# One core, a two-layer graph network: straight programs with constant waits, and a row ring released in two portions

**Trace summary.** How to read it: one execution, slowest core, us unless ns; L and a number is a source line. 1 busy time by engine, 2 the same in 40 slices (tenths; PEclk the granted TensorE clock), 3 DMA queues, 4 the chain that set the end, 5 groups by cost and what they waited for, 6 DMA issues and landing times.

```text
span 4381.2 us, 92081 instructions
## 1 busy us (share of the span) xinstructions
PE 3117.4 (71%) x18203; PEld 2519.7 (58%) x18203; DVE 2490.9 (57%) x8082; ACT 1578.7 (36%) x2332; POOL 3108.9 (71%) x3276
## 2 busy tenths in 40 slices
PE   4689888888888888888645665655656656666656
PEld 3578777777777777777434444544544444444442
DVE  3366655665665665665745555555555555555556
ACT  2355544444444544544432222222222222222214
POOL 3777777777777777777477777777777777777740
PEclk9799999999999999999865655556555666555557
DMA  5655555555555555545133333333333333333310
GB/s 120 185 161 172 163 158 149 164 157 152 167 152 154 168 148 164 162 144 169 40 98 86 79 87 79 79 87 79 79 87 79 87 79 79 87 80 79 87 33 30
DMA packets 409473, 505.06 MB, mean 115 GB/s; under 512 B 101159, under 2 KB 330081, under 8 KB 409118
## 3 DMA queue, kind: packets, MB, share of 16 engines
q1 hardware_dynamic: 301598, 284.83, 20.8%
q0 software_dynamic: 104832, 216.49, 20.4%
q10 hardware_dynamic: 2690, 0.73, 0.1%
HBM read 486.41 MB, written 15.26 MB: 115 GB/s over the span
## 4 chain that ended last, share of the span: by engine, by line
POOL 42%; PE 22%; issue 19%; DVE 6%; DMA 6%; DVEq 3%; ACT 1%; SPq 1%; ACTq 0%; POOLq 0%
POOL G L472 42%; PE bank L864 4%; PE bank L753 3%; PE bank L775 3%; PE bank L760 3%; PE bank L754 3%; DMA G<-x_tab,srcT 2%; DMA G<-q_tab,srcT 2%; PE bank L766 1%; DVEq L248 1%; DVE Z L1129 1%; DVE accT L1008 1%; PE bank L834 1%; DVE Z L998 1%; DVEq L203 1%
## 5 line engine op out<-in xcount | busy, mean ns | idle before, releaser
L472 POOL DMA_INDIRECT G<-q_tab,srcT x1612 | 1529.6, 949 | 511.0 <-issue 483.5
L472 POOL DMA_INDIRECT G<-x_tab,srcT x1612 | 1524.7, 946 | 495.9 <-issue 477.0
L864 PE MATMUL bank<-Z,G 128*128 128x128 f32 x3224 | 904.9, 435 | 303.9 <-DVE Z L1129 284.8
L864 PEld LDWEIGHTS bank<-Z,G 128*128 128x128 f32 x3224 | 725.6, 295 | 447.8 <-issue 346.8
L1008 DVE TENSOR_TENSOR accT<-accT,bank 128x128 f32 x1612 | 450.4, 279 | 731.2 <-PE bank L775 571.6
L1129 DVE TENSOR_SCALAR Z<-iota,relS,evr 128x128 f32<-128x128 f32 x1612 | 579.4, 366 | 426.5 <-issue 265.3
L753 PE MATMUL bank<-ident,G 128*128 128x128 f32 x3224 | 648.3, 284 | 140.2 <-DMA G<-q_tab,srcT 94.1
L754 PE MATMUL bank<-Z 128*128 128x128 f32 x3224 | 641.3, 282 | 0.0
L753 PEld LDWEIGHTS bank<-ident,G 128*128 128x128 f32 x3224 | 507.9, 199 | 150.6 <-issue 150.0
L1137 DVE SCALAR_TENSOR_TENSOR Z<-Z,evr,bank 128x128 f32 x1612 | 554.3, 344 | 40.3 <-DVE Z L1137 26.3
L986 DVE TENSOR_TENSOR_SCAN Z<-Z,bank 128x512 f32<-128x512 bf16 x403 | 515.7, 1280 | 73.5 <-PE bank L760 56.7
(11 more groups left out here) (163 smaller groups left out, 2220.1 us busy)
## 6 DMA issues: line engine op xcount, KB each, us to landing
Z<-p_tab SPq DMA_DIRECT2D x1612, 64.0 KB
Z<-meta SPq DMA_DIRECT2D x62, 896.0 KB
Z<-meta SPq DMA_DIRECT2D x62, 832.0 KB
Z<-meta SPq DMA_DIRECT2D x62, 768.0 KB
G<-q_tab,srcT POOLq DMA_INDIRECT x1612
G<-x_tab,srcT POOLq DMA_INDIRECT x1612
Z<-ld_d SPq DMA_DIRECT2D x1612, 0.5 KB
x_tab<-X SPq DMA_DIRECT2D x13, 264.0 KB, 2.1
```

The costliest lines, as they stand in the source:

```text
L472: return pool.indirect_dma_start(to, None, of, bass.IndirectOffsetOnAxis(ap=srcT[:, t:t + 1], axis=0))
L864: nc.tensor.matmul(bank[u][:, 0:128], G[:, s * SC + j, 1:F + 1], EW[u], start=True, stop=True).then_inc(t_mm, 1)
```

**Starting point.**

| | us |
|---|---|
| median of 3 runs | 4385.76 (4382.97 to 4386.12) |
| the profiled execution's own time | 4382.92 |
| its span in the profile | 4381.2 |
| busy: TensorE / VectorE / ScalarE / GpSimd | 3117.4 / 2490.9 / 1578.7 / 3108.9 |
| first layer's gathers, first start to last start | 96.04 to 2115.78 |
| second layer's gathers, first start to last start | 2208.46 to 4223.23 |

**Computes.**

```python
def _L0_gnn_ref(x, edge_index, W1, b1, W2, b2, W3, b3):
    h = x @ W1 + b1
    h_i, h_j = h[dst], h[src]
    e = jnp.concatenate([h_i, h_j - h_i], axis=-1)
    m = jax.nn.relu(e @ W2 + b2)
    m = jax.nn.relu(m @ W3 + b3)
    return jax.nn.relu(jax.ops.segment_max(m, dst, num_segments=N_NODES))

def _L1_gnn_ref(node_feats, src, dst, ...):
    logit = (node_feats @ we_dst)[dst] + (node_feats @ we_src)[src] + be
    logit = jnp.where(logit >= 0, logit, NEG_SLOPE * logit)
    m = jax.ops.segment_max(logit, dst, num_segments=N)
    ev = jnp.exp(logit - m[dst])
    a = ev / jax.ops.segment_sum(ev, dst, num_segments=N)[dst]
    hv = node_feats @ w_proj + b_proj
    c = jax.ops.segment_sum(hv[src] * a[:, None], dst, num_segments=N)
    h = jax.nn.relu(jnp.concatenate([jax.nn.elu(c), node_feats], axis=1) @ w1 + b1)
    h = jax.nn.relu(h @ w2 + b2)
    return batch_norm(h, gamma, beta)       # mean and variance over the nodes

x = layernorm(x + L0(x)); x = layernorm(x + L1(x))
```

**Modification.** The first-layer and second-layer programs of SyncE, ScalarE, TensorE and VectorE are written out in full, without loops; every wait in them is against a constant. The helper `settle` (a semaphore release ahead of a wait) and some waits that others imply are gone from them, as are the copies into `endS` and `relS`; several buffers rotate by `k % 3` where they went by a function of g; VectorE's `ends` is split between other steps; and TensorE counts `z_ld` twice a half pass. GpSimd waits in the first layer at groups 0 and 7 of a pass alone: ahead of its groups 0 to 6 until TensorE has finished the same slots' groups 0 to 6 of the pass before, and ahead of 7 to 12 likewise. The diff is cut to its core.

```diff
-        def groups(eng, stages):
-            def a_pass(i, upto=GROUPS):
-                for g in range(upto):
-                    for k, f in stages:
-                        gg, ii = (g - k, i) if g >= k else (g - k + GROUPS, i - 1)
-                        if isinstance(i, int) and (ii < 0 or ii >= PASSES):
-                            continue
-                        f(ii * GROUPS + gg, gg, ii)
-            a_pass(0)
-            with eng.Fori(1, PASSES) as i:
-                a_pass(i)
-            a_pass(PASSES, max(k for k, _ in stages))
+        def groups(stages):
+            for step in range(K0 + max(k for k, _ in stages)):      # K0 = PASSES * GROUPS
+                for k, f in stages:
+                    if 0 <= step - k < K0:
+                        f(step - k, (step - k) % GROUPS)
...
             for k in range(PASSES * GROUPS):                         # GpSimd
                 g = k % GROUPS
-                after(pool, x_mm, k - GROUPS + 1)
+                if g in (0, 7):
+                    after(pool, x_mm, min(k + (6 if g == 0 else 5), K0 - 1) - GROUPS + 1)
                 for j in range(GT):
                     gather(G[:, g * GT + j, 0:F], q_tab[:, :], k * GT + j).then_inc(landed[g], 16)
...
                     if j % HC == 0:
                         after(pool, t_mm, (q - 2) * SC + j + HC)
-                        after(pool, z_mm, q - 1)
...
-            def pre(k, g, i):                                        # TensorE
+            def pre(k, g):
                 pe.wait_ge(landed[g], i * 64 + 64)
                 pe.wait_ge(win_in[g], i * 64 + 64)
                 pe.wait_ge(oh_ok, k + 1)
-                after(pe, relu_ok, used2(k, g))
...
-            def ends(k, g, i):                                       # VectorE
-                after(dve, o_mm, k - 1)
-                if g == 0:
-                    after(dve, eoh_ok, k * GT)
-                    v.tensor_copy(endS[:, 0, :], endT[:, ds(i * PASS, PASS)]).then_inc(ends_in, 1)
-                    dve.wait_ge(ends_in, i + 1)
-                for j in range(GT):
-                    c = g * GT + j
-                    v.tensor_scalar(EOH[ring(g)][:, j, :], iota_w, endS[:, 0, c:c + 1], None, ALU.is_equal).then_inc(eoh_ok, 1)
+            def ends(*tiles):
+                def f(k, g):
+                    for j in tiles:
+                        made = v.tensor_scalar(EOH[k % 3][:, j, :], iota_w, endT[:, k * GT + j:k * GT + j + 1], None, ALU.is_equal)
+                    if j == GT - 1:
+                        made.then_inc(eoh_ok, 1)
+                return f
...
-            groups(dve, [(6, add_up(0)), (2, scan), (6, add_up(1)), (4, ends), (6, add_up(2)), (6, add_up(3))])
+            groups([(6, add_up(0)), (2, scan), (6, add_up(1)), (4, ends(0)), (6, add_up(2)), (4, ends(1)), (6, add_up(3)), (4, ends(2, 3))])
...
-            second(0)
-            with dve.Fori(1, PASSES - 1) as i:
-                second(i)
-            second(PASSES - 1, last=True)
+            for q in range(2 * PASSES):
+                s = q % 2
+                softmax(q, s)
+                for j in range(3):
+                    weigh(q * SC + j, s, j)
+                for j in range(SC):
+                    t = q * SC + j
...
+                    sum_up(t, s, j, here[j % LD])
```

More of the change, by code:

```diff
@@ L34 @@
 NEG = -1.0e38
+K0 = PASSES * GROUPS
 assert TILES == PASS * PASSES == ROWS * COLS and PASS == GT * GROUPS
@@ L266, in by_block @@
             return a.rearrange("f (b q) -> f q b", b=SB)
[L268 to L273, removed]
         def stage(eng, unit, parity):
@@ L328, in _, with windows @@
             sp.wait_ge(list_tr, 3 * COLS)
[L331 to L334, removed]
+            def windows(k, g):
+                at = bases(mybir.EngineType.SP, k * GT, GT)
+                after(sp, x_mm, k - GROUPS + 1)
                 for j in range(GT):
@@ L340, in spread @@
                 after(sp, scan_ok, (i - 1) * GROUPS + b)
-                after(sp, dist_ok, (i - 1) * GROUPS + b)
-                settle(sp, "sp")
                 for k in range(2):
@@ L345, in spread @@
                                  meta[k:k + 1, ds(i * (PASS * T) + a * CH, (b - a) * CH)].broadcast_to([128, (b - a) * CH])).then_inc(bc_in[half], 16)
[L347 to L357, removed]
+            for k in range(K0):
+                i, g = divmod(k, GROUPS)
+                if g in (0, 7):
+                    spread(i, g // 7)
+                windows(k, g)
             def store_tab(h, p, w):
@@ L385, in load_group @@
                 after(sp, sq2_a, 2 * (q - 1))
-                settle(sp, "sp")
                 sp.dma_start(near[:, s, :], meta[0:1, ds(q * (SC * T), SC * T)].broadcast_to([128, SC * T])).then_inc(near_in[s], 16)
                 after(sp, dif_ok, q - 1)
-                settle(sp, "sp")
                 sp.dma_start(mts[s][0:SC], meta[1:4, ds(q * (SC * T), SC * T)].rearrange("k (t e) -> t k e", e=T)).then_inc(meta_in[s], 16)
[L392 to L396, removed]
+            for q in range(2 * PASSES):
+                load_group(q, q % 2)
             sp.wait_ge(sum_ok, TILES)
@@ L546, in _, with distance, one_hot, relu @@
             keep_list(endT, 2)
[L549 to L555, removed]
+            def distance(k, g):
+                if g in (0, 7):
+                    act.wait_ge(bc_in[g // 7], k // GROUPS * 32 + 32)
+                nc.scalar.activation(SQ[k % 3], bc[:, 0, g * CH:(g + 1) * CH], ACT.Square, bias=neg_p).then_inc(dist_ok, 1)
+            def one_hot(k, g):
                 act.wait_ge(dist_ok, k + 1)
-                after(act, x_mm, k - 1)
-                nc.scalar.activation(OH[ring(g)], SQ[ring(g)], ACT.Relu, bias=ones[:, 0:1], scale=-1.0).then_inc(oh_ok, 1)
-            def relu(k, g, i):
+                nc.scalar.activation(OH[k % 3], SQ[k % 3], ACT.Relu, bias=ones[:, 0:1], scale=-1.0).then_inc(oh_ok, 1)
+            def relu(k, g):
+                if k == 3:
+                    act.wait_ge(v_mm, 1)
                 act.wait_ge(x_mm, k + 1)
-                after(act, v_mm, k - 1)
-                nc.scalar.activation(M1[ring(g)], bank[g % 2][:, :], ACT.Relu).then_inc(relu_ok, 1)
-            def evac(k, g, i):
+                nc.scalar.activation(M1[k % 3], bank[k % 2][:, :], ACT.Relu).then_inc(relu_ok, 1)
+            def evac(k, g):
+                if k + 3 >= K0:
+                    act.wait_ge(o_mm, k - 2)
                 act.wait_ge(s_tr, k + 1)
-                after(act, o_mm, k - 1)
-                nc.scalar.copy(STs[ring(g)], bank[4 + g % 2][:, :]).then_inc(st_ok, 1)
-            groups(act, [(0, distance), (0, one_hot), (1, relu), (4, evac)])
+                nc.scalar.copy(STs[k % 3], bank[4 + k % 2][:, :]).then_inc(st_ok, 1)
+            groups([(0, distance), (0, one_hot), (1, relu), (4, evac)])
             act.wait_ge(acc_ok, TILES)
@@ L615, in near_hot @@
                 act.wait_ge(sq2_a, 2 * q + c + 1)
-                after(act, z_ld, (q - 1) * SC + (c + 1) * HC)
+                after(act, z_ld, 2 * (q - 1) + c + 1)
                 nc.scalar.activation(OH2[c], SQ2, ACT.Relu, bias=ones[:, 0:1], scale=-1.0).then_inc(oh2_ok, 1)
@@ L620, in spread_windows @@
                 act.wait_ge(lw_tr, q + 1)
-                after(act, z_ld, (q - 1) * SC)
+                after(act, z_ld, 2 * (q - 1))
                 nc.scalar.copy(part(s, 0), bank[7][:, 64:64 + SC]).then_inc(lw_hi, 1)
             def keep_z(q, s):
-                act.wait_ge(z_ld, (q + 1) * SC)
+                act.wait_ge(z_ld, 2 * (q + 1))
                 after(act, z_mm, q - 1)
@@ L647, in weights @@
                     keep_z(q + 1, 1 - s)
-            def second(i, last=False):
-                for s in range(2):
-                    weights(i * 2 + s, s, not last, not (last and s == 1))
             act.wait_ge(cleared, 3)
@@ L659, in _ @@
             keep_z(0, 0)
-            second(0)
-            with act.Fori(1, PASSES - 1) as i:
-                second(i)
-            second(PASSES - 1, last=True)
+            for q in range(2 * PASSES):
+                weights(q, q % 2, q + 2 < 2 * PASSES, q + 1 < 2 * PASSES)
             def spread_inv(c, p, w):
@@ L742, in _ @@
             tr_list(relend, 2, 6)
-            def pre(k, g, i):
+            def pre(k, g):
+                i = k // GROUPS
                 pe.wait_ge(landed[g], i * 64 + 64)
@@ L749, in pre @@
                 pe.wait_ge(oh_ok, k + 1)
-                after(pe, relu_ok, used2(k, g))
                 for j in range(GT):
-                    o = bank[g % 2][:, j * 128:(j + 1) * 128]
+                    o = bank[k % 2][:, j * 128:(j + 1) * 128]
                     nc.tensor.matmul(o, G[:, g * GT + j, 0:F], ident[:, :], start=True, stop=False)
-                    last = nc.tensor.matmul(o, Pwin[:, g * GT + j, :], OH[ring(g)][:, j * 128:(j + 1) * 128], start=False, stop=True)
```

(136 more changed lines are left out.)

21 lines of the change are left out of this document (5 added, 16 removed).

**Forecast.** The prediction took GpSimd's gathers to bound both layers, 3224 x 1.25 = 4030 of 4386 us. It summed 4386 + 9 (stop) - 2 (drain) = 4393 us and forecast 4392 us, range 4382 to 4402.

**After the run.** New time over old: 1.0028, so close to no change.

The kernel after takes 4397.29 us (median of 17 runs, 4394.56 to 4399.42), the kernel before 4384.9 us beside it (17 runs, 4381.66 to 4387.59). The ratio is 1.0028, 95% interval 1.002 to 1.0035: about 12 us slower. The profiled execution of the kernel after has a span of 4395.0 us.

The account below looks back on a forecast made before the run.

Parts of the forecast that it names:

- within 0.2%: Outcome for the whole kernel: time within 0.2% of the kernel before; chance 57%.
- slower by over 0.2%: Outcome for the whole kernel: time more than 0.2% above the kernel before; chance 35%.
- the sum: Whole kernel: 4386 us before, plus 9 for GpSimd's stop, minus 2 for the first layer's drain, giving 4393 us.
- one stop of GpSimd at the first reuse of the ring: First layer, gather 53: GpSimd waits for seven finished TensorE groups instead of one, standing still once for about 9 us.
- No second stop is due: First layer after gather 53: TensorE, 3.2 us a group against GpSimd's 5.0, catches up and keeps several groups in reserve.
- the strongest way to "slower": TensorE and VectorE: fetching longer programs beside gather transfers causes pauses of a few us, outgrowing the ring's reserve; about 4405 us.
- The drain of the first layer: After the first layer's last gather, 22.2 us until GpSimd clears memory: 1 to 3 us of loop exits and waits go.
- buy slack and no time inside the layers: Both layers: straight programs drop waits, releases and loop returns on engines that already keep up, so they save no time.
- the 1.25 us pitch: Both layers: GpSimd itself sets the distance between gather starts, 0.95 us long with about 0.31 us before each.

**Why the prediction was right in its range and wrong in one step.**

Predicted were 4392 us, range 4382 to 4402, with "within 0.2%" as the likeliest outcome; measured were 4397.29 us, 0.28% over before. The time lies in the range; of the three outcomes, slower by over 0.2% came, which had 35%. That the range held owes something to its width: a loss of 6.6 us, nearly as large as the whole rise that the sum gave, is missing from the sum.

**The main cause: one stop of GpSimd at the first reuse of the ring.** The prediction said: gather 53 would have to wait for seven finished groups of TensorE where it had waited for one, which costs 9 us once. In the profiled execution GpSimd stood still for 7.56 us ahead of that gather, 7.3 us more than its usual gap. This is 7 of the 12 us. With the waits put back to every group, in the kernel otherwise as after, the time fell from 4397.29 to 4388.06 us, from 12.4 us over the kernel before to 5.0 over it (4383.03 beside these runs); putting them back for the first reuse alone gave the same, 4388.05. With the two portions alone in the kernel before, the time rose by 7 us, to 4390.26 us beside 4383.03. So the mechanism is shown from both sides. The size varies with TensorE's start: the stop cost 7.3, 7.6 and 9.6 us in three profiled executions: of the kernel after, of the kernel before with the two portions alone, and of the kernel after with two instructions of VectorE added in its second layer. There TensorE ended its seventh group 75.6, 75.9 and 77.9 us behind GpSimd's first gather. In the execution of before from which the 9 us were worked out this was 77.3 us. Part of that is TensorE's clock: its granted clock from 150 to 172 us (0.50 is the lower of its two levels, 1.2 GHz, and 1.00 the upper, 2.4 GHz) was 0.92 in after, 0.84 in before and 0.81 in the execution with 9.6 us.

**"No second stop is due": right.** TensorE took 3.0 us a group for its first seven and 4.0 us for the next ones, against GpSimd's 5, and no distance between two gathers exceeds 1.5 us afterwards, with straight programs or with loops. The danger named as the strongest way to "slower", pauses for fetching the long programs that outgrow the ring's reserve, did not come, so the outcome with 35% came by another way. The two queues of the page that carry instructions moved 1.91 + 2.38 = 4.29 MB instead of 2.77 + 0.25 = 3.02, and no distance between gathers shows a wait for it. These are the lines on the DMA queues (packets, MB, share of 16 engines' span), the first two of before, the last two of after:

```profile
q14 instruction: 338, 2.77, 0.2%
q8 instruction: 15, 0.25, 0.0%
...
q8 instruction: 145, 2.38, 0.2%
q14 instruction: 233, 1.91, 0.1%
```

**The drain of the first layer: right in size.** The prediction took 1 to 3 us off the stretch behind the first layer's last gather, for loop exits and register waits; from the last gather of the first layer to the first of the second it is 90.81 us instead of 92.68. The kernel after with waits at every group has 90.82, the kernel before with the portions alone 92.65, and the kernel before with the second layer alone written out 92.68, so the 1.9 us belong to the rewritten first-layer programs.

**The step that failed: the straight programs "buy slack and no time inside the layers".** The prediction took the 1.25 us pitch as GpSimd's own and therefore as fixed, and had no term for it in its sum. In fact a gather is held when VectorE runs certain instructions at its start. Straight programs have no register waits, and the softmax chain of VectorE at the head of each half pass ran earlier: its maximum of `fw` and `bk` (two running maxima of the logits) started in the median 0.06 us ahead of the fourth gather's start (half passes 5 to 29) where it had been 0.70 us behind it. The gather then lasts 1.017 us instead of 0.947 on average over the 62 half passes, 4.3 us. In 57 of them its length is 0.94 us plus the time by which the maximum outlasts the gather's first 0.12 us; in the other five the maximum starts too late to hold it. With smaller lengthenings further on, the second layer became 6.6 us longer. Writing out only the second layer in the kernel before lengthened it by 3.4 us (fourth gather 1.029 us) and the kernel from 4383.03 to 4387.39 us. Delaying the maximum in the kernel after by two instructions whose results nobody reads (one input in PSUM, one in SBUF) brought the second layer back from 2021.32 to 2014.50 us, 4.5 us of it in the fourth gather. The same two instructions in the kernel before, with all its loops, moved the maximum onto the fifth gather, whose mean rose from 0.944 to 0.978 us; the time of the whole kernel, 4384.3 us beside 4382.71, does not resolve so little. An engine with slack thus cost time by being early. TensorE's clock is not the cause: its granted clock from 2400 to 3000 us fell from 0.57 to 0.52, but it was 0.53 in the kernel with the delay, whose second layer is as short as before, and 0.60 with the second layer alone written out, which is longer.

That VectorE can hold GpSimd is what the Trainium skill states in "SBUF — State Buffer", section "Who interferes with whom": an instruction of VectorE with both inputs in SBUF contends with GpSimd's reads, one with a single SBUF input outside the two-port modes doesn't, and issue order decides who blocks. The trace agrees on the first two: the maximum, both inputs in SBUF, held the gather to 1.10 us, and the pair added for the delay, one input in PSUM and one in SBUF, lay over the start of a gather of 0.94 us. On the third the runs are mixed, as said below.

**The sum.** 9 - 2 = +7 us was predicted and +12 came. The profiled executions give 7.9 for the first layer, -1.9 for the drain and 6.6 for the second layer, +12.6 together. The missing term is the 6.6; against it, the stop was 1.7 us smaller than the 9. The last stretch, 1.5 us longer in after, I do not count: it is between 159.2 and 160.5 us in all six kernels of the experiments, also in those that touch nothing there, and 157.97 in the one execution of before, so it is scatter between executions as far as these runs show.

Left open: the longer gathers 17 to 21 in after. There VectorE's comparison in `weigh` often ends 0.15 to 0.17 us into the gather, which then lasts 0.97 us. The lengths follow the comparison's end, but no run isolated them, and the rule of the maximum does not carry over as it stands: comparisons that started later, so that they ran on to 0.26 to 0.45 us into a gather, left it at 0.945 us (125 gathers). Which of the other edits (the dropped waits, the list read without its copy) brought that phase about was not tried.

**What to carry to other kernels.**

Before coarsening the release of a ring, look at its first reuse: there the producer is a whole ring ahead and the consumer has barely started, so the steady reserve counts for nothing. Release piece by piece in the first round (here that gave back all of it) and coarsely later, if at all. And where the bottleneck is a strict rhythm of short instructions, check what the freed engines will run at the moments when each of them starts: speeding up an engine with slack can move its work onto those moments, in every round alike.

**What the runs showed of the hardware.**

A gather of 128 rows on GpSimd takes 0.94 us with a gap of 0.30 us, in the first layer with or without a wait in front; the first gather of a half pass has a gap of 0.38. A sensitive moment lies about 0.12 us behind its recorded start: the maximum (one VectorE instruction, both inputs in SBUF, 26 x 128, 0.26 us), where it starts no later than 0.08 us behind the gather, delays the gather by the time that it runs beyond that moment, up to a length of 1.15 us. The same instruction 0.19 or 0.66 us into the gather costs nothing. An instruction with one input in PSUM did not hold a gather even where it was long: VectorE's scan of the first layer (128 x 512, 1.27 us, one input in SBUF and one in PSUM) ran over that moment of 372 gathers in after, and they last 0.945 us on average. GpSimd's timeline of after shows longer gathers five times in a row, where the rhythm of the comparison in `weigh` (one 128 x 128 input and two scalars per partition, all in SBUF) meets theirs:

```profile
2460.88 0.94 POOL L439 DMA_INDIRECT G<-x_tab,srcT  x1 [0.30 <-issue]
2462.13 0.96 POOL L439 DMA_INDIRECT G<-x_tab,srcT  x1 [0.30 <-issue]
2463.40 0.97 POOL L439 DMA_INDIRECT G<-x_tab,srcT  x1 [0.30 <-issue]
2464.67 0.97 POOL L439 DMA_INDIRECT G<-x_tab,srcT  x1 [0.30 <-issue]
2465.95 0.98 POOL L439 DMA_INDIRECT G<-x_tab,srcT  x1 [0.30 <-issue]
2467.23 0.97 POOL L439 DMA_INDIRECT G<-x_tab,srcT  x1 [0.30 <-issue]
2468.51 0.94 POOL L439 DMA_INDIRECT G<-x_tab,srcT  x1 [0.30 <-issue]
```

Here are the comparisons around the third of these gathers:

```profile
2462.57 0.57 DVE L1066 TENSOR_SCALAR Z<-iota,relT,evr 128x128 f32<-128x128 f32 x1
2463.20 0.35 DVE L1066 TENSOR_SCALAR Z<-iota,relT,evr 128x128 f32<-128x128 f32 x1
```

The second ends 0.15 us into the gather that starts at 2463.40. The first starts 0.44 us into the gather of 2462.13 and is itself stretched, to 0.57 us from 0.35: the hold also works the other way. Of the 1612 comparisons of after 248 last over 0.40 us, up to 0.59. As VectorE has slack, this cost nothing that the gathers show.

Who wins when both start together is not settled. With the second layer alone straight, a maximum that started 0.06 us behind the gather still held it:

```profile
2699.95 1.14 POOL L472 DMA_INDIRECT G<-x_tab,srcT  x1 [0.30 <-issue]
2700.01 0.25 DVE L1100 TENSOR_TENSOR Z<-Z 26x128 f32<-26x128 f32 x1
```

In the kernel after with two instructions added ahead of the maximum, a subtraction of the same form that started level with the gather was itself stretched, from 0.28 to 0.32 us, and the gather kept its 0.94:

```profile
2482.36 0.32 DVE L1052 TENSOR_TENSOR Z<-Z 26x128 f32<-26x128 f32 x1
2482.36 0.94 POOL L439 DMA_INDIRECT G<-x_tab,srcT  x1 [0.30 <-issue]
```
